# Reordering the first rows of a conditioned attention kernel: exponentials, weight copies and loads, and the places of a staging ring

## The edit

Four lists are reordered, and the ring's places are shifted by one, so that the last chunk in the places of `pa`, `pb`, `yt` and `res` is chunk 14, 15, 16 and 17, and 18 (it was 15, 16, 17 and 18, and 14). The lower parts of chunks 16 and 18 are made by VectorE, not by GpSimd. In the diff, row 1's q on TensorE (`q_product(1, 0)`) comes ahead of row 0's second scores.

```diff
--- before.py
+++ after.py
@@ -191,7 +191,7 @@
         per = C // LATENT
         CHUNKS = ([("kd", k) for k in range(0, KC, per)] + [("kv", 0)] + [("q", k) for k in range(KC)]
                   + [("o", k) for k in range(KC)])
-        POOLS = [c for c in CHUNKS if c[0] == "o" and c[1] % 2]
+        POOLS = [("o", 1), ("o", 3)]
         LOWS = [c for c in CHUNKS if c not in POOLS]
 
         def split_done(chunk):
@@ -200,10 +200,10 @@
             return lo_split, LOWS.index(chunk) + 1
 
         def ring_slot(chunk):
-            return CHUNKS.index(chunk) % RING
+            return (CHUNKS.index(chunk) + 1) % RING
 
         def chunk_here(chunk):
-            return chunk_loaded[ring_slot(chunk)], 16 * (CHUNKS.index(chunk) // RING + 1)
+            return chunk_loaded[CHUNKS.index(chunk) % RING], 16 * (CHUNKS.index(chunk) // RING + 1)
 
         def split_of(chunk):
             kind, k = chunk
@@ -299,7 +299,7 @@
                     if again(b):
                         sp.wait_ge(out_stored, 32 * b)
                     else:
-                        sp.wait_ge(*split_done(("o", 3)))
+                        sp.wait_ge(*split_done(("o", KC - 1)))
                     sp.dma_start(res[:, :], x[bass.ds(b, 1), :, :].rearrange("a t c -> (a t) c")).then_inc(res_loaded, 16)
 
             def store(b, n):
@@ -317,7 +317,7 @@
                     sp.wait_ge(*split_done(CHUNKS[n - RING]))
                 src = {"kd": lambda: w_kd[k // per, :, :], "kv": lambda: w_kv,
                        "q": lambda: w_q[k, :, :], "o": lambda: w_o[k, :, :]}[kind]()
-                sp.dma_start(ring[:, n % RING, :], src).then_inc(chunk_loaded[n % RING], 16)
+                sp.dma_start(ring[:, ring_slot(CHUNKS[n]), :], src).then_inc(chunk_loaded[n % RING], 16)
 
             def load_chunks(first, last):
                 for n in range(first, last + 1):
@@ -347,18 +347,27 @@
             load_mod(2)
             load_chunk(12)
             spread_k(0)
-            load_chunks(13, 14)
+            load_chunks(13, 15)
             spread_q(0, 0)
+            spread_ckv(1)
             spread_x(2)
-            load_chunk(15)
-            spread_ckv(1)
+            load_chunks(16, 17)
+            load_x(3)
             spread_q(0, 1)
-            load_x(3)
-            load_chunks(16, 17)
+            load_chunk(18)
             spread_k(1)
-            load_chunk(18)
+            spread_q(1, 0)
             spread_p(0, 0)
-            spread_q(1, 0)
+            spread_ckv(2)
+            spread_q(1, 1)
+            spread_p(0, 1)
+            load_x(4)
+            load_mod(3)
+            spread_x(3)
+            load_res(0)
+            spread_p(1, 0)
+            spread_k(2)
+            spread_q(2, 0)
 
             def slot(i):
                 load_x(i + 3)
@@ -374,8 +383,7 @@
                 spread_k(i + 1)
                 spread_q(i + 1, 0)
 
-            for i in range(1, 3):
-                slot(i)
+            slot(2)
             with sp.Fori(3, B - 3) as i:
                 slot(i)
             for i in range(B - 3, B + 2):
@@ -481,8 +489,8 @@
             def out_product(b, n, half):
                 if live(b):
                     if not again(b) and n == 0 and half == 0:
-                        pe.wait_ge(*split_done(("o", KC - 2)))
-                        pe.wait_ge(*split_done(("o", KC - 1)))
+                        pe.wait_ge(*split_done(POOLS[-1]))
+                        pe.wait_ge(*split_done(LOWS[-1]))
                     if half == 0:
                         pe.wait_ge(y_ready[0], b + 1)
                     if half == 1 or n == 1:
@@ -515,12 +523,12 @@
             q_product(1, 1)
             scores(0, 0)
             kv_product(1)
+            q_product(1, 0)
             scores(0, 1)
-            q_product(1, 0)
             ckv_product(2)
             q_product(2, 1)
+            scores(1, 0)
             pv_product(0, 0, 0)
-            scores(1, 0)
             kv_product(2)
             scores(1, 1)
             pv_product(0, 1, 0)
@@ -613,7 +621,7 @@
                     if again(b):
                         act.wait_ge(pv_done[p], 2 * b)
                     else:
-                        act.wait_ge(*split_done(CHUNKS[3 * RING + p]))
+                        act.wait_ge(*split_done(CHUNKS[3 * RING - 1 + p]))
                     for r in range(4):
                         n = 4 * e + r
                         ex = act.activation(probs[p][:, r % 2, 2 * (e % 2) + r // 2, :],
@@ -628,7 +636,7 @@
                         act.wait_ge(out_done[0], b)
                         act.wait_ge(out_done[1], b)
                     else:
-                        act.wait_ge(*split_done(CHUNKS[3 * RING + 2]))
+                        act.wait_ge(*split_done(CHUNKS[3 * RING + 1]))
                     act.activation(yt[:, 0, p, :, :].rearrange("p j (i b) -> p i j b", b=SQ),
                                    Y_BANK[p][:, :].rearrange("p (i j b) -> p i j b", i=NSQ, b=SQ), ACT.Copy
                                    ).then_inc(y_hi[p], 1)
@@ -655,16 +663,17 @@
             split_qt_hi(0, 0)
             split_chunks_hi(14, 14)
             split_ckvt_hi(1)
-            split_qt_hi(0, 1)
             split_chunks_hi(15, 15)
             modulate_lower(2)
-            split_chunks_hi(16, 18)
             exps(0, 0)
+            split_qt_hi(0, 1)
             exps(0, 1)
+            split_chunks_hi(16, 16)
             copy_v(1, 1)
             exps(0, 2)
             split_kt_hi(1)
             exps(0, 3)
+            split_chunks_hi(17, 18)
             split_qt_hi(1, 0)
             split_y_hi(0, 0)
 
@@ -843,7 +852,7 @@
                 if live(b):
                     dve.wait_ge(y_hi[p], b + 1)
                     if not again(b):
-                        dve.wait_ge(*split_done(CHUNKS[3 * RING + 3]))
+                        dve.wait_ge(*split_done(CHUNKS[3 * RING + 2]))
                     part = [yt[:, s, p, :, :].rearrange("p j (i b) -> p i j b", b=SQ) for s in range(2)]
                     dve.tensor_tensor(part[1], Y_BANK[p][:, :].rearrange("p (i j b) -> p i j b", i=NSQ, b=SQ),
                                       part[0].bitcast(F32), ALU.subtract).then_inc(y_ready[p], 1)
@@ -932,36 +941,38 @@
             square_x(2)
             square_q(0, 0)
             turn_q(0, 1)
+            square_ckv(1)
             split_chunk_lo(11)
-            square_ckv(1)
+            split_kt_lo(0)
             square_q(0, 1)
-            split_kt_lo(0)
             split_chunk_lo(13)
             modulate_upper(2)
             split_chunk_lo(15)
+            maxima(0, 0)
+            maxima(0, 1)
+            turn_k(1)
             row_stats(3)
             halves_counted(3)
-            maxima(0, 0)
+            square_k(1)
             aggregate(3)
-            maxima(0, 1)
-            turn_k(1)
-            maxima(0, 2)
-            square_k(1)
-            maxima(0, 3)
-            split_chunk_lo(17)
             invert(0, 0)
             split_h_hi(2)
-            square_p(0, 0)
             turn_q(1, 0)
+            maxima(0, 2)
+            maxima(0, 3)
+            split_chunk_lo(16)
             square_q(1, 0)
             turn_q(1, 1)
+            square_p(0, 0)
             invert(0, 1)
+            square_ckv(2)
+            split_kt_lo(1)
+            split_chunk_lo(17)
+            split_chunk_lo(18)
             normalise(3)
-            split_kt_lo(1)
-            square_ckv(2)
             square_q(1, 1)
+            square_p(0, 1)
             square_x(3)
-            square_p(0, 1)
             row_stats(4)
             halves_counted(4)
             maxima(1, 0)
@@ -1087,16 +1098,14 @@
             split_chunk_lo(12)
             split_qt_lo(0, 0)
             split_ckvt_lo(1)
+            split_chunk_lo(14)
+            add_k(1)
             split_qt_lo(0, 1)
-            split_chunk_lo(14)
-            split_chunk_lo(16)
             inverse_deviation(3)
-            add_k(1)
             normalise_probs(0, 0)
+            split_h_lo(2)
+            add_q(1, 0)
             normalise_probs(0, 1)
-            split_h_lo(2)
-            split_chunk_lo(18)
-            add_q(1, 0)
             add_q(1, 1)
             normalise_probs(0, 2)
             normalise_probs(0, 3)
```

## The computation

```python
proj = t_emb @ W_ada.T + b_ada                 # scale, shift per row
h = layernorm(x) * (1 + scale) + shift
q = h @ Wq.T                                   # 16 heads of 64
c_kv = h @ Wkd.T                               # latent, 256
k, v = c_kv @ Wku.T, c_kv @ Wvu.T              # 4 kv heads of 64
q, k = rope(q), rope(k)
attn = softmax(q @ k.T / 8)                    # mask is empty at 128 tokens
y = attn @ v
out = x + y @ Wo.T
```

## The kernel as it stood

| | us |
|---|---|
| median of 3 runs | 2113.61 (2113.05 to 2115.09) |
| the profiled execution: time / span | 2115.7 / 2113.9 |
| PE busy | 2045.1 (97%) |
| DVE busy | 1357.6 (64%) |
| POOL busy | 971.2 (46%) |
| ACT busy | 839.9 (40%) |

### Its profile

The page is one execution under the profiler, slowest core; times in us unless marked ns, Lnnn a source line. Parts: engine busy times, 40 slices in busy tenths (PEclk is TensorE's granted clock), DMA queues, the critical chain, the costliest instruction groups (busy, mean ns, idle before and its releaser), DMA issues.

```text
span 2113.9 us, 33865 instructions
## 1 busy us (share of the span) xinstructions
PE 2045.1 (97%) x10184; PEld 1632.2 (77%) x10184; DVE 1357.6 (64%) x2454; ACT 839.9 (40%) x2837; POOL 971.2 (46%) x781
## 2 busy tenths in 40 slices
PE   5589999999999999999999999999999999999998
PEld 2377887887887888888888788788788788788775
DVE  5566666666666666666666666666666666666643
ACT  2434433433433433433443443443343343343342
POOL 0544444454454354454454444444444445445432
PEclk9889999999999999999999999999999999999999
DMA  9344544544544444454454454454454454454443
GB/s 339 118 104 125 142 114 120 141 119 118 136 123 121 129 128 117 127 137 110 126 137 112 124 137 114 124 139 114 122 142 114 119 141 120 118 136 124 111 109 90
DMA packets 308323, 271.80 MB, mean 129 GB/s; under 512 B 107856, under 2 KB 271824, under 8 KB 307280
## 3 DMA queue, kind: packets, MB, share of 16 engines
q1 hardware_dynamic: 308304, 271.58, 48.4%
HBM read 86.37 MB, written 34.08 MB: 57 GB/s over the span
## 4 chain that ended last, share of the span: by engine, by line
PE 93%; DMA 2%; DVE 1%; POOL 1%; SPq 1%; ACT 0%; issue 0%; DVEq 0%; ACTq 0%; POOLq 0%
PE bank_g L390 17%; PE bank_h L390 16%; PE bank_a L390 16%; PE bank_b L390 16%; PE bank_c L390 13%; PE bank_h L478 3%; PE bank_g L478 3%; PE bank_a L462 2%; PE bank_d L462 2%; PE bank_f L462 2%; PE bank_e L462 2%; SPq L241 1%; DMA ada_w<-in_w_ada 1%; POOL wo L1056 0%; DMA xs<-in_x 0%
## 5 line engine op out<-in xcount | busy, mean ns | idle before, releaser
L1043 POOL TENSOR_TENSOR q_nat<-q_nat,turned 128x512 f32<-128x512 f32 x128 | 207.3, 1619 | 638.9 <-DVE turned L764 638.9
L390 PE MATMUL bank_g<-wo,yt 128*128 128x512 f32 x1536 | 379.4, 396 | 0.0
L390 PE MATMUL bank_h<-wo,yt 128*128 128x512 f32 x1536 | 372.4, 391 | 0.0
L390 PEld LDWEIGHTS bank_g<-wo,yt 128*128 128x128 f32 x1536 | 283.6, 188 | 110.5 <-issue 52.1
L390 PE MATMUL bank_a<-wq,ht 128*128 128x512 f32 x1536 | 361.8, 391 | 5.7 <-DVE wq L876 3.9
L390 PE MATMUL bank_b<-wq,ht 128*128 128x512 f32 x1536 | 361.9, 390 | 3.6 <-DVE turned L764 3.6
L390 PEld LDWEIGHTS bank_a<-wq,ht 128*128 128x128 f32 x1536 | 288.9, 188 | 68.3 <-DVE wq L876 5.6
L390 PEld LDWEIGHTS bank_b<-wq,ht 128*128 128x128 f32 x1536 | 284.2, 188 | 60.8 <-issue 4.1
L390 PEld LDWEIGHTS bank_h<-wo,yt 128*128 128x128 f32 x1536 | 284.3, 188 | 59.4 <-issue 1.6
L606 ACT ACTIVATE qt<-q_raw 128x512 fp32r<-128x512 f32 x128 | 144.8, 1131 | 451.4 <-DMA q_raw<-qsq 451.4
L390 PEld LDWEIGHTS bank_c<-wkd,ht 128*128 128x128 f32 x1536 | 191.6, 195 | 73.9 <-issue 49.5
(11 more groups left out here) (102 smaller groups left out, 2924.3 us busy)
## 6 DMA issues: line engine op xcount, KB each, us to landing
xs<-in_x SPq DMA_DIRECT2D x64, 512.0 KB, 3.8
xt<-xsq SPq DMA_DIRECT2D x256, 128.0 KB, 2.8
q_raw<-qsq SPq DMA_DIRECT2D x512, 64.0 KB, 2.1
pa<-psq SPq DMA_DIRECT2D x256, 128.0 KB, 2.6
pb<-psq SPq DMA_DIRECT2D x256, 128.0 KB, 2.7
res<-in_x SPq DMA_DIRECT2D x64, 512.0 KB, 3.6
out_y<-res SPq DMA_DIRECT2D x128, 256.0 KB, 2.9
ada_w<-in_w_ada SPq DMA_DIRECT2D x8, 1024.0 KB, 12.1
```

Of the source, the lines that this page charges most:

```text
L390: mm = pe.matmul(bank_ap, stationary(s, k), moving(m, k), start=(k == n_k[0] and (s, m) == PASSES[0]), stop=(k == n_k[1] and (s, m) == PAS ...
L1043: pool.tensor_tensor(q_nat[:, :], q_nat[:, :], turned[:, :], ALU.add).then_inc(q_added[n], 1)
```

## Timing with the edit

New time over old: 0.9966, so close to no change.

The changed kernel takes 2107.55 us (median of 6 runs, 2105.75 to 2108.56) against 2114.35 us before (6 runs, 2112.66 to 2116.13): 6.8 us less, a ratio of 0.9966 with a 95% interval of 0.9954 to 0.9978. The forecast was 2096.6 us, in a range of 2090 to 2103.

The account below looks back on a forecast made before the run. TensorE was taken to bound the kernel after the first 140 us. Of an estimated 18.7 us at the first output product plus part of 7.5 us, 17 us were taken off: 2113.6 - 17 = 2096.6 us, range 2090 to 2103.

Parts of the forecast that it names:

- The first wait: TensorE's 16.1 us ahead of row 2's latent product; exponentials forecast at about 79, product at about 88, 17 us earlier.
- The step that failed: Behind row 2's latent product: row 1's second-half scores near 109, first output product near 113.5 instead of 132.26, 18.7 us.
- one wait of 5 us for row 1's second q: Ahead of row 1's second-half scores: 5 us wait on q's spread, VectorE doing the last two weight copies first.
- the two waits on the latent's lower part: TensorE's two early waits, together 7.5 us, of which the forecast said a part goes too.
- The named way to fail: VectorE's longer queue and SyncE's in-order spreads keep the first output product at 132; about 2114 us, within 0.2%: chance 0.04.
- savings in the first rows last to the end: TensorE is busy without a gap after the first 140 us, so whatever the first rows save stays saved.

## Afterwards

### Why the direction was right and the time was wrong

**The first wait went nearly as forecast.** The forecast was that ScalarE's exponentials of row 0 stood behind the rounding of the last weight chunk, that taking them ahead would start them at about 79 us and row 2's latent product at about 88, and that this was worth 17 us there. The exponentials started at 81.12, the product at 90.66 instead of 104.97, 14.3 us earlier, and its wait fell from 16.1 to 2.0 us. By the trace the product's input, row 2's h, was held last by something else, TensorE's product of row 1's q: VectorE waited 2.13 us for it before it rounded h at 87.48. The exponentials alone, moved in the kernel before, gave 3.8 us of time (2109.37 against 2113.16): there the product waited 12.7 us for the copy of row 1's v, which was still behind the last chunk's rounding.

**The step that failed is the one after it.** The forecast had, behind that product, one wait of 5 us for row 1's second q, and the first output product near 113.5 us. It started at 124.62, 11 us later; the time is 2107.55 instead of 2096.6, 11 us later too. Of the two waits on the latent's lower part, 7.5 us in the kernel before, it said only that a part would go too. Instead the one ahead of row 2's k/v product grew from 6.0 to 14.8 us. The forecast named nothing of what stood ahead of the latent's rounding in two lists: on ScalarE row 1's first exponentials, on VectorE, ahead of their maxima, the statistics of row 4's x. The change itself had put that x's load behind twelve more issues. The 5 us wait on row 1's second q did not show in the changed kernel: its scores ran right behind the k/v product.

**Main cause of the measured outcome:** the order gains 14.3 us at row 2's latent product, and loses about half of it again at the k/v product, which waits 14.8 us (6.0 before) while VectorE stands at the statistics of row 4's x. That x is asked for at 110.11 us instead of 117.46, 7.4 us earlier, and that, not the 14.3 us, is what passed to the end: the k/v product came 6.9 us earlier and the kernel got 6.8 us faster (2107.55 against 2114.35). Three runs of the changed kernel with one more edit each show it: with only row 1's first maxima put ahead of those statistics it took 2101.56 us and the wait was 4.9 us; with only x of row 4 loaded ahead of row 0's second probabilities it took 2104.26 us, the k/v product 3.0 us earlier; with only the latent's rounding put ahead of row 1's exponentials it took 2107.55 us, unchanged, because the wait, 12.7 us, moved to row 1's second scores.

**The named way to fail was real in part.** The forecast had feared that VectorE's longer queue and SyncE's in-order spreads would delay row 1's second q. What they delayed was x of row 4, and they act through the same wait. With the lower parts of weight chunks 17 and 18 made behind row 3's transpose the kernel took 2104.23 us, 3.3 us less by the medians, with 1.9 us at the k/v product. With x loaded ahead of four of SyncE's issues it was 3.3 us less too.

**That savings in the first rows last to the end** was right: in both kernels TensorE shows no wait from the first output product to 2043 us, and the rows compared took 31.45 us each in both.

**Left open:** of the 11 us by which the forecast missed, the maxima's place accounts for 6.0 by the medians, and for 4.8 when each is reckoned from the kernel before that ran beside it. The rest was not isolated. With the maxima ahead, TensorE still waited 4.9 us for the latent and 1.1 us for exponentials, and VectorE reached those maxima only at 106.74 us; how much of that is its longer queue is not shown, as no run put the maxima and the copies, or the maxima and x's load, in their better places together.

### What to carry to other kernels

When a wait of 16 us is to be taken out, walk every engine's list on from there, not only the chain of data: for each instruction on the new path ask what stands ahead of it in its list and what that waits for, down to the load of a row that has nothing to do with it. An operation that waits for a transfer should stand behind work whose inputs are ready: here that one place in VectorE's list was worth 4.8 to 6.0 us. And when moving an operation only changes which product waits, look at what both share.

### What the runs showed of the hardware beyond that

An operation of VectorE or GpSimd can take longer when it overlaps one of the other. In the changed kernel, VectorE's timeline and then GpSimd's:

```profile
66.92 2.17 DVE L885 TENSOR_TENSOR wo<-ring,wo 128x1024 fp32r<-128x1024 f32 x1
...
75.65 3.70 DVE L742 TENSOR_SCALAR xt<-xt,mod 128x128 f32<-128x128 f32 x4 [1.04 <-DMA xt<-xsq]
79.27 1.21 DVE L885 TENSOR_TENSOR wo<-ring,wo 128x1024 fp32r<-128x1024 f32 x1
```

```profile
67.98 3.38 POOL L1067 TENSOR_TENSOR wo<-ring,wo 128x1024 fp32r<-128x1024 f32 x1
...
76.64 2.38 POOL L1067 TENSOR_TENSOR wo<-ring,wo 128x1024 fp32r<-128x1024 f32 x1
```

The same kind of weight copy took VectorE 2.17 us at 66.92, when GpSimd was adding q until 68.02, and 1.21 us at 79.27, with GpSimd idle. It took GpSimd 3.38 us at 67.98, when VectorE's copy ran until 69.09. At 76.64 it took GpSimd 2.38 us, although VectorE's four modulations ran beside it: there it was VectorE that lost. The four took 3.70 us, one of them 2.41 alone, and ended just after GpSimd's copy did, at 79.02; four such modulations take 1.11 us at 127.46, with GpSimd idle. The Trainium skill, in "SBUF — State Buffer", section "Terms", describes a port pair that VectorE and GpSimd arbitrate for, and that one holds for its whole instruction while the other is blocked; the modulation of 2.41 us beside a copy of 2.38 us agrees with that.

TensorE also came back slower from its longest wait. Stretches at row 2's k/v product (length; busy PE, PEld, DVE, ACT, POOL; granted clock, of full speed; DMA share; GB/s), in the changed kernel, then in the one that differs from it only in rounding row 2's latent ahead of row 1's first exponentials:

```profile
118.60:121.60 3.00, 2.91 (x7) 2.33 (x8) 0.20 (x1) 1.63 (x9) 2.72 (x3) 0.50 0.00 0
```

```profile
105.60:107.30 1.70, 1.67 (x6) 1.08 (x6) 1.42 (x2) 0.00 (x0) 0.00 (x0) 1.00 0.34 77
```

Row 2's k/v product took 2.93 us after 14.8 us of idling, at a granted clock of 0.50, the lower level of 1.2 GHz. With the latent rounded first, it ran after 1.8 us of idling at a granted clock of 1.00, the upper level of 2.4 GHz, and took 1.67 us. So the long wait cost its length and 1.3 us more at the first product behind it. After a short wait it went either way: in the last rows a q product that had waited 1.78 us in both kernels took 5.71 us in the changed one, at a granted clock of 1.00, and 7.29 us in the one before, at 0.76.
